# Post-attention stage: roots and reciprocals on 32-row tiles, head outputs moved by identity products, another order on TensorE

**Trace summary.** How to read it: one execution, slowest core, us unless ns; L and a number is a source line. 1 busy time by engine, 2 the same in 40 slices (tenths; PEclk the granted TensorE clock), 3 DMA queues, 4 the chain that set the end, 5 groups by cost and what they waited for, 6 DMA issues and landing times.

```text
span 3054.5 us, 32937 instructions
## 1 busy us (share of the span) xinstructions
PE 2607.0 (85%) x11562; PEld 1524.8 (50%) x11562; DVE 2005.4 (66%) x2272; ACT 1292.2 (42%) x2048; POOL 1384.2 (45%) x712
## 2 busy tenths in 40 slices
PE   6998758858888999989558869978997879999998
PEld 2554524423477999865123323323332333577776
DVE  4668865546655666665389799889878877742223
ACT  3433124422123556433437455544655333243433
POOL 0222246631040000140088898889789888222221
PEclk9999689989989999999889899989998999999999
DMA  5443953252063667541145445444544456300000
GB/s 204 128 135 93 116 104 82 57 172 108 1 218 113 235 240 251 184 148 53 42 129 149 134 146 161 149 127 149 152 132 135 148 158 176 147 1 14 1 14 28
DMA packets 279780, 376.81 MB, mean 123 GB/s; under 512 B 126896, under 2 KB 148400, under 8 KB 274384
## 3 DMA queue, kind: packets, MB, share of 16 engines
q1 hardware_dynamic: 273936, 349.67, 38.9%
q0 software_dynamic: 5120, 16.78, 1.6%
q10 hardware_dynamic: 576, 8.39, 0.7%
HBM read 318.94 MB, written 67.37 MB: 126 GB/s over the span
## 4 chain that ended last, share of the span: by engine, by line
PE 60%; DVE 15%; issue 9%; POOL 8%; ACT 3%; DMA 3%; SPq 1%; DVEq 0%; POOLq 0%; ACTq 0%
PE psum L1793 9%; POOL arena L698 5%; PE psum L1918 4%; PE psum L1919 4%; POOL arena L704 3%; PE psum L1739 3%; PE psum L1830 2%; PE psum L2512 2%; PE psum L1644 2%; PE psum L1646 2%; PE psum L1645 2%; PE psum L447 2%; PE psum L1891 2%; PE psum L440 2%; PE psum L1892 2%
## 5 line engine op out<-in xcount | busy, mean ns | idle before, releaser
L698 POOL TENSOR_TENSOR arena<-arena 128x1024 f32<-128x1024 f32 x256 | 636.2, 2498 | 229.1 <-PE psum L1793 118.3
L1793 PE MATMUL psum<-arena,cst 128*128 128x512 f32 x1024 | 529.3, 657 | 183.6 <-POOL arena L704 135.2
L938 ACT ACTIVATE psum<-arena,negA 128x512 f32<-128x512 f32 x512 | 333.4, 682 | 411.3 <-DVE arena L1351 364.5
L1793 PEld LDWEIGHTS psum<-arena,cst 128*128 128x128 f32 x1024 | 200.2, 207 | 500.0 <-issue 230.1
L1351 DVE TENSOR_TENSOR_SCAN arena<-psum,arena 128x512 f32<-128x512 f32 x256 | 310.9, 1214 | 69.1 <-POOL arena L698 50.8
L1351 DVE TENSOR_TENSOR_SCAN psum<-psum,arena 128x512 f32<-128x512 f32 x256 | 299.0, 1213 | 84.9 <-POOL arena L698 84.4
L704 POOL TENSOR_TENSOR arena<-arena 128x1024 f32<-128x1024 f32 x128 | 315.4, 2464 | 28.0 <-DVE arena L1351 27.9
L725 POOL TENSOR_TENSOR arena<-arena 128x512 f32<-128x512 f32 x64 | 94.2, 1472 | 329.4 <-ACT arena L1049 298.0
L1739 PE MATMUL psum<-arena 128*128 128x512 f32 x512 | 234.3, 602 | 7.7 <-DVE arena L1317 5.2
L671 POOL DMA_INDIRECT arena<-o_scr,r_ix x32 | 34.2, 1068 | 381.5 <-DMA o_scr<-arena 372.2
L1918 PE MATMUL psum<-r 128*128 128x512 f32 x512 | 203.6, 398 | 1.0 <-issue 1.0
(11 more groups left out here) (313 smaller groups left out, 5314.7 us busy)
## 6 DMA issues: line engine op xcount, KB each, us to landing
arena<-bc_scr SPq DMA_DIRECT2D x256, 512.0 KB, 5.2
arena<-w_exp SPq DMA_DIRECT2D x23, 1408.0 KB, 6.1
arena<-in_gu SPq DMA_DIRECT2D x48, 512.0 KB, 4.7
arena<-in_inw SPq DMA_DIRECT2D x32, 512.0 KB, 4.4
arena<-in_dn SPq DMA_DIRECT2D x31, 512.0 KB, 6.9
x_scr<-arena SPq DMA_DIRECT2D x23, 512.0 KB, 6.3
arena<-x_scr SPq DMA_DIRECT2D x23, 512.0 KB, 7.1
o_scr<-arena SPq DMA_DIRECT2D x23, 512.0 KB, 5.8
```

The lines of the kernel that those rows point to most:

```text
L698: nc.gpsimd.tensor_tensor(dB[:, k % 4], du[:, j:j + 2], BC[:, k % RING, 0].unsqueeze(1).broadcast_to([P, 2, T]), ALU.mult).then_inc(s["db_ ...
L938: nc.scalar.activation(psum[:, bank], dt[:, b % 2, j + t], ACT.Exp, scale=negA2[:, at:at + 1]).then_inc(s["da_ok"], 1)
L1793: ins = mm(psum[:, t], ident, dB[:, k % 4, t], start=False, stop=(n == NS - 1))
```

**Old kernel.**

| of the profiled execution | |
|---|---|
| time of the execution | 3056.32 us |
| span, first to last instruction | 3054.5 us |
| TensorE busy (share of the span) | 2607.0 us (85%) |
| VectorE busy | 2005.4 us (66%) |
| ScalarE busy | 1292.2 us (42%) |
| GpSimd busy | 1384.2 us (45%) |
| mean granted TensorE clock | 0.937 of full |
| last store of `O` issued by the recurrence's end | at 647.31 us |
| first shared-expert product | at 852.56 us |

**Computes.**

```python
def _gated_delta_rule(q, k, v, g, beta): ...       # a scan over the tokens; 16 heads, 32 values each
o = _gated_delta_rule(q, k, v, g, beta)            # (4, 512, 16, 32)
o = o * rsqrt(mean(o * o, axis=-1) + eps)          # one root per token and head
o = o * silu(g_out.reshape(B, T, H, DV))           # the gate, computed earlier
x = layernorm(x + o.reshape(B, T, 512) @ o_w.T)    # one mean and one root per token
# then: logits = x @ gate_weight.T, softmax, top 2 of 8 experts, and the expert and shared products
```

**Modification.** It replaces how the stage moves and normalizes its values; what is computed stays the same.

- The store to `o_fm` and the reload are gone. `values_back` multiplies slices of `O` by an identity block, one product for each head, and writes four heads to the four 32-row groups of one bank. Squares and the product with the gate read that bank.
- The head means are made by `hsel`, so that 16 heads of one token quarter (128 tokens) fill 16 of 32 rows, and four token quarters fill four row groups: root and reciprocal run on 128 x 128. `hselT` spreads the reciprocals back over the values (`spread_roots`), into banks 0 to 3, and `times_inverse` multiplies by them.
- The layer norm's variance is made in the same way (`var_rows_pe`), with root and reciprocal on 128 x 128 and `spread_rows_pe` in front of the scaling.
- The tokens `x` are loaded by sequence, each awaited by its own residual sum, where before one load of all was awaited by the first projection.
- The gate's product moves from GpSimd to VectorE; GpSimd builds `hsel` and `hselT`.
- On TensorE the values of the next sequence, and the spreading for the sequence before, run between the channel tiles of a projection. The `pace` products of the stage are gone.
- The last sequence is scaled, given its logits and routed behind the start of the shared-expert products. The exponentials of all four sequences are taken in one instruction.

Left out of the diff: the lists of semaphores and of views, `o_fm`, and the places of `r_e4` and `r_sum`.

```diff
         gl = view(41984, 4096, "p (s k t) -> p s k t", s=2, k=KT)
         osq = view(34560, 2048, "p (k t) -> p k t", k=KT)
-        ostd = view(20480, 2048, "p (k t) -> p k t", k=KT)
+        ostd = view(32000, P)
+        hsel = view(32128, 128, "p (j i) -> p j i", j=KT)
+        hselT = view(32256, 512, "p (j m) -> p j m", j=KT)
         wo = view(23808, 2048, "p (k m) -> p k m", k=KT)
...
         def attn_post_sync(sp):
-            def store(b):
-                sp.dma_start(o_fm[b].rearrange("(g v) t -> v g t", v=DV),
-                             O[DV * b:DV * b + DV].rearrange("p g h t -> p (g h) t")).then_inc(s[f"o_out{b}"], 16)
+            def gates(b):
+                if b >= 2:
+                    sp.wait_ge(s["og_ok"], 4 * (b - 1))
+                sp.dma_start(gl[:, b % 2].rearrange("p k t -> p (k t)"), g_scr[b]).then_inc(s[f"ol_in{b % 2}"], 16)
+            def tokens(b):
+                sp.dma_start(x[:, :, b * T:(b + 1) * T], a["x"][:, :, b * T:(b + 1) * T]).then_inc(s[f"o_out{b}"], 16)
+            gates(0)
+            sp.dma_start(wo, a["wo"]).then_inc(s["xl_in"], 16)
             for b in range(B):
-                u = b % 2
-                if b == 0:
-                    store(0)
-                if b >= 2:
-                    sp.wait_ge(s["y_mm"], b - 1)
-                sp.dma_start(gl[:, u].rearrange("p k t -> p (k t)"), g_scr[b]).then_inc(s[f"ol_in{u}"], 16)
-                sp.wait_ge(s[f"o_out{b}"], 16)
-                sp.dma_start(ot[:, u], o_fm[b].rearrange("(k p) t -> p k t", p=P)).then_inc(s[f"ol_in{u}"], 16)
-                if b == 0:
-                    for n in range(1, B):
-                        store(n)
-                    sp.dma_start(wo, a["wo"]).then_inc(s["xl_in"], 16)
-                if b == 1:
-                    sp.dma_start(x, a["x"]).then_inc(s["xl_in"], 16)
+                if b:
+                    gates(b)
+                tokens(b)
+        rowq = [slice(32 * q, 32 * q + 32) for q in range(4)]
+        colq = [slice(P * q, P * q + P) for q in range(4)]
+        def var_rows_pe(pe, q):
+            pe.wait_ge(s["ln_sq"], q + 1)
+            for k in range(KT):
+                for r, t in zip(rowq, colq):
+                    ins = nc.tensor.matmul(psum[r, 7, 0:P], onesd[:, 0:32], lnsq[:, k, t], start=(k == 0), stop=(k == KT - 1))
+            ins.then_inc(s["ln_var"], 1)
+        def root_rows_act(act, q):
+            act.wait_ge(s["ln_var"], q + 1)
+            nc.scalar.activation(lnstd[:, 0:P], psum[:, 7, 0:P], ACT.Sqrt, bias=epsc[:, 3:4], scale=1.0 / 256).then_inc(s["ln_std"], 1)
+        def inverse_rows_dve(dve, q):
+            dve.wait_ge(s["ln_std"], q + 1)
+            if q:
+                wait(dve, "ln_b", 4 * q)
+            nc.vector.reciprocal(lnrs[:, 0:P], lnstd[:, 0:P]).then_inc(s["ln_c2"], 1)
+        def spread_rows_pe(pe, q):
+            pe.wait_ge(s["ln_c2"], q + 1)
+            for n, r in enumerate(rowq):
+                if n >= 2:
+                    wait(pe, "ln_b", 4 * q + n - 1)
+                nc.tensor.matmul(psum[:, 6 + n % 2, colq[n // 2]], onesd[r, :], lnrs[r, 0:P], start=True, stop=True).then_inc(s["ln_b"], 1)
+        def apply_rows_dve(dve, q):
+            xb = x[:, :, q * T:(q + 1) * T].rearrange("p k (h w t) -> p k h w t", h=2, w=2)
+            wait(dve, "ln_b", 4 * q + 4)
+            for w in range(2):
+                rs = psum[:, 6 + w, 0:2 * P].rearrange("p (h t) -> p h t", h=2).unsqueeze(1).broadcast_to([P, KT, 2, P])
+                ins = nc.vector.tensor_tensor(xb[:, :, :, w], xb[:, :, :, w], rs, ALU.mult)
+            ins.then_inc(s["ln_done"], 1)
         def ln_act(act, q):
...
-        def route_exp(act, b):
-            act.wait_ge(s["rt_d"], b + 1)
-            nc.scalar.activation(r_e, r_e, ACT.Exp).then_inc(s["rt_a"], 1)
         def moe_act(act):
             cp = nc.scalar.copy
...
                     nc.scalar.activation(o, G[b][:, t, w], ACT.Identity, scale=wtop[:, w, i:i + 1]).then_inc(s["cm_a"], 1)
-            act.wait_ge(s["ln_done"], B)
-            round_x(0)
             for n in range(NA):
                 silu(n)
...
                 ch.link(v.max(r_top[:, t], r_lg[:, t]))
                 ch.link(v.max_index(r_ix[:, t], r_top[:, t], r_lg[:, t]))
-            v.tensor_tensor(r_e, r_top, r_top[:, :, 0:1].broadcast_to([P, 4, E]), ALU.subtract).then_inc(s["rt_d"], 1)
+            v.tensor_tensor(r_e4[:, tb], r_top, r_top[:, :, 0:1].broadcast_to([P, 4, E]), ALU.subtract).then_inc(s["rt_d"], 1)
             ch.link(v.tensor_copy(r_ixf, r_ix[:]))
             io = iota8.unsqueeze(1).broadcast_to([P, 4, E])
...
                 ch.link(v.tensor_tensor(hot[:, i, tb], r_ixf[:, :, i:i + 1].broadcast_to([P, 4, E]), io, ALU.is_equal))
             v.tensor_tensor(both[:, tb], hot[:, 0, tb], hot[:, 1, tb], ALU.add).then_inc(s["mk_ok"], 1)
-            dve.wait_ge(s["rt_a"], b + 1)
-            ch.link(v.tensor_reduce(r_sum, r_e, AX_X, ALU.add))
-            ch.link(v.reciprocal(wtop[:, 0, tb], r_sum))
-            ch.link(v.tensor_tensor(wtop[:, 1, tb], r_e[:, :, 1], wtop[:, 0, tb], ALU.mult))
+        def route_weights_dve(dve, ch):
+            v = nc.vector
+            dve.wait_ge(s["rt_a"], 1)
+            ch.link(v.tensor_reduce(r_sum, r_e4, AX_X, ALU.add))
+            ch.link(v.reciprocal(wtop[:, 0], r_sum))
+            ch.link(v.tensor_tensor(wtop[:, 1], r_e4[:, :, 1], wtop[:, 0], ALU.mult))
         def slots_dve(dve, ch):
...
             rest_x(0)
             split_gu(0)
+            inverse_rows_dve(dve, B - 1)
             split_dn(0)
+            apply_rows_dve(dve, B - 1)
+            split_gu(1)
+            route_dve(dve, B - 1, ch)
+            route_weights_dve(dve, ch)
             for n in range(NA):
-                if n + 1 < NA:
+                if 0 < n < NA - 1:
                     split_gu(n + 1)
                 gate_times_up(n)
...
                     return
                 if t == 0:
-                    pe.wait_ge(s["ln_std"], B)
                     pe.wait_ge(s["ln_done"], B)
                 else:
...
             for n in range(NA):
                 gate_or_up(n, 0)
-                tile_in(3 * n)
+                if n == 0:
+                    spread_rows_pe(pe, B - 1)
+                else:
+                    tile_in(3 * n)
+                if n == 1:
+                    ranks()
                 gate_or_up(n, 1)
+                if n == 0:
+                    logits_pe(pe, B - 1)
+                    tile_in(0)
                 tile_in(3 * n + 1)
-                if n == 0:
-                    ranks()
                 if n == NA - 1:
                     tokens_t(0)
...
                     pool.wait_ge(s["t_in"], 16 * B)
                     expand(TX[:, u, B:], MT[:, B:], i, s["tp_ok"])
-            for b in range(B):
-                u = b % 2
-                pool.wait_ge(s[f"ol_in{u}"], 32 * (b // 2 + 1))
-                if b == 1:
-                    route_consts_pool(pool)
-                nc.gpsimd.tensor_tensor(gl[:, u], gl[:, u], ot[:, u], ALU.mult).then_inc(s["og_ok"], 1)
+            pool.wait_ge(s["o_ok"], 2 + 2 * NCH)
+            g = nc.gpsimd
+            g.memset(epsc[:, 3:4], EPS_LN / 256).then_inc(s["hs_ok"], 1)
+            wait(pool, "hs_ok", 1)
+            for n, r in enumerate(rowq):
+                ch.link(g.iota(hsel[r], [[-4, KT], [1, 32]], base=-n, channel_multiplier=0, allow_small_or_imprecise_dtypes=True))
+                ch.link(g.iota(hselT[r].rearrange("p j (a m) -> p j a m", a=4), [[-4, KT], [-1, 4], [0, 32]], base=0,
+                               channel_multiplier=1, allow_small_or_imprecise_dtypes=True))
+            g.tensor_scalar(hsel, hsel, 0.0, 1.0 / DV, ALU.is_equal, ALU.mult).then_inc(s["hs_ok"], 1)
+            g.tensor_scalar(hselT, hselT, 0.0, None, ALU.is_equal).then_inc(s["hs_ok"], 1)
+            route_consts_pool(pool)
             moe_pool(pool)
             scan_pool(pool)
...
             def o_square(b):
-                act.wait_ge(s[f"ol_in{b % 2}"], 32 * (b // 2 + 1))
                 if b:
-                    act.wait_ge(s["ms_mm"], 4 * b)
-                nc.scalar.activation(osq, ot[:, b % 2], ACT.Square).then_inc(s["osq_ok"], 1)
+                    act.wait_ge(s["ms_mm"], b)
+                for j in range(KT):
+                    wait(act, "o_re", 4 * b + j + 1)
+                    nc.scalar.activation(osq[:, j], psum[:, 4 + j % 2], ACT.Square).then_inc(s["osq_ok"], 1)
             def o_root(b):
                 if b:
-                    act.wait_ge(s["on2"], 4 * b)
-                for j in range(4):
-                    act.wait_ge(s["ms_mm"], 4 * b + j + 1)
-                    nc.scalar.activation(ostd[:, j], psum[:, 4 + j % 2], ACT.Sqrt, bias=epsc[:, 2:3]).then_inc(s["ostd_ok"], 1)
+                    wait(act, "ob_mm", b)
+                act.wait_ge(s["ms_mm"], b + 1)
```

(113 more changed lines are left out.)

**Predicted.** No single engine was taken to bound the kernel, but a chain through DMA, then TensorE, ScalarE and VectorE. Gains of 21, 9 and 16 us made 46 us of 3054.6, less 3 us for cold stretches: 3012 us, range 2994 to 3036.

**Outcome.** The edit saved 1.5% of the run time.

The kernel after takes 3012.08 us, the median of 4 runs (3007.68 to 3018.03); the kernel before, beside it, 3055.28 us (3050.62 to 3060.0). The ratio is 0.9849, 95% interval 0.983 to 0.9868: 43 us faster. The profiled execution of after has a span of 3016.2 us, against 3054.5 us: 38.3 us less.

What follows compares the result with a forecast made beforehand.

Steps and rivals of the forecast that it cites:

- stretches at a low clock: Whole stage: cold TensorE stretches were to take 3 us off the summed gain of 46 us.
- entry: Recurrence to first output projection: start at 20 to 28 us after the recurrence instead of 45.8; gain about 21 us.
- sequences: Between output projections (called batches): 32.5 us apart instead of 35.5 on average, TensorE setting the pace; gain 9 us.
- tail: Last projection to shared products: products begin behind the variance, logits and routing slip between them; gain about 16 us.
- 25.5 us load of all tokens: Entry of the kernel before: said to stand, with a store and a reload, ahead of the first output projection.
- estimate of 1 us for a group of four identity products: Entry: 1 us for each identity group, as four column groups already run side by side, eight instructions in 0.22 us.
- a dozen: Between projections: TensorE's values, means, spreading and logits put at a dozen us, beside a projection of 14.0 us.
- the stall: Tail: a 5 us stall for the exponential ahead of the first SiLU, within the term of about 16 us.
- The slower side: Stage: unpaced small products keep TensorE at half clock; four projections at 28 us cost 56 us, giving 3065 us; slower 0.04.

**Why the prediction was right, and where its terms were off.**

Forecast were 3012 us; measured were 3012.08 us, ratio 0.9849 (0.983 to 0.9868), and 38.9 us less than before in a later set of runs (3019.85 against 3058.74 us). The direction and the sum were right. That the sum came out to within 1 us is luck, since the errors of its terms cancelled: 21 + 9 + 16 us, less 3 us for stretches at a low clock, were forecast for entry, sequences and tail, and 27.5 + 3.1 + 8.7 us were measured, 39.3 us of stage. The stage runs from the end of the recurrence to the third group of shared-expert products (a group is the gate and the up product of one pass); the entry is its part up to the first output projection, the sequences go on to the end of the fourth projection, and the tail is the rest.

The main cause of the gain is the roots and reciprocals on 32-row tiles, together with the order that goes with them. With the identity products (which stand in place of the store and reload of the values) and the new end (the last sequence finished behind the first shared products) both undone, the stage still took 199.1 us, against 224.1 us before and 184.8 us after: 25.0 of 39.3 us. Of these, 16.8 us lie in the entry and 8.2 us in the sequences. In the entry 11.5 us come from a projection operand that is complete earlier, 10.3 us of it VectorE's shorter work, and 5.3 us from a shorter wait behind that operand. VectorE's reciprocals of the head roots fell from 53.5 to 3.8 us in the stage, those of the layer norm from 13.4 to 3.8 us. How much of the 8.2 us in the sequences is due to the tiles and how much to the order was not separated, and two profiles of the kernel after differ there by 4.7 us. Loading the tokens by sequence, put alone on the kernel before, gave nothing (ratio 0.9992, 0.9979 to 1.0004), and the layer norm's short roots alone gave 7.7 us of stage, 4.1 us of them in the tail. The new end is worth 8.6 us: undone alone, it lengthened the tail from 49.3 to 57.9 us and nothing else.

**Entry, forecast 21 us, measured 27.5 us.** The first projection was said to start 20 to 28 us after the recurrence; it starts at 18.3 us, where it was 45.8 us. The direction of the argument was right and its cause partly wrong. The forecast put the 25.5 us load of all tokens in front of the first projection because the chain of waits named it. TensorE's idle time that this load ended was 2.4 us; the reload of the second sequence's values and its head means stood right beside it. A chain names the last releaser, and what a removal is worth is the distance to the next one. The forecast's entry didn't name VectorE's reciprocals, and the traces show them as its largest part. Before, the projection's operand was complete 36.4 us behind the recurrence, with 16.05 us of VectorE from the first root on. With the store and reload put back alone, so with short roots behind the same round trip, it was complete at 26.1 us, with 5.72 us of VectorE: 10.3 us of the entry are the short roots. In the kernel after it is complete at 18.1 us: the round trip was worth 7.9 us. The remaining 9.3 us are the wait behind a complete operand, 9.4 us before and 0.1 us after, that is, the second sequence's head means and then the load of all tokens, of which the later one alone ended only 2.4 us of it. The estimate of 1 us for a group of four identity products, taken from the small products of the recurrence, was right at the full clock: 1.85 us for two groups (3.68 us in the entry, where the granted clock was 0.64). The trace agrees here with the Trainium skill, page "TensorEngine Tiling (Array Packing)", section "Theoretical Speedup", which allows four column tiles of 32 up to 4 times the throughput: sixteen instructions of 512 columns took 1.85 us (0.116 us each) in 32-column tiles, and eight of the projection 3.63 us (0.454 us each), a ratio of 3.9.

**Sequences, forecast 9 us, measured 3.1 us** (4.4 us in the starts of the projections, less 1.3 us in the fourth). In a second profile of the same kernel the sequences took 1.6 us more than before, so it is not shown that this term gained anything. The forecast was 32.5 us from one projection to the next; it is 34.0 us, and 35.0 us in the second profile. TensorE does set the pace, as forecast: the chain of a sequence is projection, logits, mean, centering, squares, variance. The second sequence, 34.8 us, shows which part was too small. The identity products, means, spreading and logits were put at a dozen and took 12.9 us, 3.7 us of it identity products. The projection was put at 14.0 us and its four channel tiles took 15.9 us: its first tile, behind the wait for the squares, took 4.98 us where the others took 3.63 us (granted clock 0.83 from 697 to 707 us, 1.00 from 707 to 727 us), and the kernel before had no such cold start, with 13.7 to 14.0 us for each projection. The clock took the mean of the third sequence too, 5.25 us against 3.55 us at the full clock; but the kernel before had means of 5.41 and 5.25 us. The 3 us that the forecast took off for cold stretches is of the right order for one profile; the second lost 5.5 us more in the stage. The identity products were sized rightly, yet most of them needn't be there: with them kept for the first sequence alone and DMA carrying the others, the way from the first to the fourth projection fell from 102.0 to 87.1 us and the kernel took 3007.07 us, ratio to before 0.9832 (0.9815 to 0.985).

**Tail, forecast 16 us, measured 8.7 us.** The first shared product came 22.2 us earlier relative to the last projection, and 13.5 us of it were given back. The step that was too small is the stall, put at 5 us for the exponential ahead of the first SiLU. It is there, but lasts 8.1 us: the logits end at 812.6, the exponential starts at 815.0, the SiLU at 816.6, and the second group of shared products at 820.7 us. With the exponentials behind the second group the tail shrank by 2.8 us only, since the transposes and their copies, which alternate on one bank, take 4.5 us in the same place. Not forecast were those, the second group's products falling back to the lower of TensorE's two levels (0.43 us each at 1.2 GHz, against 0.23 us at 2.4 GHz in the first group from 804 us on; the granted clock was 0.56 from 813 to 821 us), and that the last logits and mean would run cold too (4.20 and 6.17 us, where the granted clock was 0.69).

**The slower side** was half clock through all projections, 56 us. It did not come: the granted clock over the projections was 0.94 in the first profile and 0.90 in the second. Eleven dummy products behind each mean changed nothing that can be measured (ratio to before 0.9868, beside 0.9873 without them), where a gain of 3 to 5 us had been expected. In the trace of that kernel they stand in the chain themselves, 2.37 us in the second and in the third sequence, in front of the spreading of the next roots, and the means ahead of them still took 5.73 and 6.25 us.

The identity products as a whole are a small term, not the heart of the gain: with store and reload in their place the entry was 11.3 us longer (3.5 us of it the load of `wo`, queued behind the stores), the way from the first to the fourth projection 7.5 us shorter, and the kernel took 3019.77 us, ratio 0.9881 (0.9851 to 0.9912), beside 0.9849 and 0.9873 with them. The stage was 3.8 us longer, and two profiles of one kernel differ by more than that.

**What to carry to other kernels.**

When a per-group scalar is repeated over many rows, compute its root and reciprocal once, packed on 32-row groups, and spread it with a small product: here 66.9 us of reciprocals on VectorE became 7.6 us, for two spreading steps of 1 to 2 us a sequence on TensorE. A move inside the chip pays where the engines would wait for the round trip, at the entry of a stage, and costs where they would not: doing it for the first sequence alone took another 14.9 us out of the way from the first to the fourth projection. Before pricing the removal of the wait that a chain names, look for what would have ended that wait next; and before filling a gap with other work, look what that work was covering where it stood.

**What the runs showed of the hardware that was not expected.**

TensorE's clock differs between executions of one program at the same places. Busy time of each engine over the four projections, with the granted clock (PEclk) behind it, of two profiles of the kernel after and of the one with identity products for the first sequence alone:

```profile
666.80:784.00 117.20, 105.92 (x626) 49.94 (x626) 47.05 (x78) 16.89 (x22) 0.00 (x0) 0.94 0.14 51
```

```profile
659.70:781.50 121.80, 110.55 (x626) 51.87 (x626) 47.07 (x78) 16.90 (x22) 0.00 (x0) 0.90 0.13 48
```

```profile
665.80:769.30 103.50, 92.25 (x531) 47.77 (x531) 46.09 (x78) 16.08 (x22) 0.00 (x0) 0.95 0.36 127
```

The instructions of the first two are the same; 0.04 of granted clock is 4.6 us of TensorE's busy time. What decides between them was not found. The Trainium skill, page "TensorE: Matmul & The Clock Gate", section "Part 1: The HAM clock gate (the "warmup" mystery)", says that the gate's observation runs free of the kernel's start, which would allow such differences; no run here shows it.

Changing from 128x128 products to 32x32 tiles and back inside a projection left no idle time in the chain of waits: a channel tile of the projection between two pairs of identity groups took 3.63 us, and three in a row without any took 10.50 us, 3.50 us each, so a change there and back shows 0.13 us at most.

A change of function set on ScalarE cost 1.28 us here, between the exponential's end at 815.32 and the SiLU's start at 816.63, 0.01 us after the load. The Trainium skill, page "ScalarE: Activation LUTs", section "What ACT_TABLE_LOAD costs", gives about 2.66 us for a switch, 1283 ns of load and the rest a drain; the load agrees, the drain doesn't show in this trace.
